# Key stacks zeroed by halves on two engines, ones set later, and five score banks with one value bank

### What is the reference?

```python
# L0: queries from x, keys and values from ctx, 16x16 weights shared by the heads
k = ctx.reshape(B, -1, 16, 16) @ wk;  q = x.reshape(B, -1, 16, 16) @ wq;  v = ctx... @ wv
attn = softmax(where(mask == 0, -1e20, q k^T) / 16)
x = layernorm(attn v @ w_out + b_out + x) * g1 + beta1
x = layernorm(relu(x @ w_ff1 + b_ff1) @ w_ff2 + b_ff2 + x) * g2 + beta2
# L1: pre-norm block
h = layernorm(x) * g + b;  x = x + mha(h, h, h, tgt_mask)      # self-attention
h = layernorm(x) * g + b;  x = x + mha(h, ctx, ctx, None)      # cross-attention
h = layernorm(x) * g + b;  x = x + relu(h @ ff_w1 + ff_b1) @ ff_w2 + ff_b2
```

### What does the change do?

Each lane's key stack is zeroed in two halves, one by VectorE and one by GpSimd, both from the start and for lane 0 first; its semaphore now counts two. GpSimd no longer waits for VectorE's zeroing. The ones of the value tiles are set lane by lane in the step `v0`, and lane 1's constant rows of ones are written in its `rows` step. The cast of the identity moves from the start into the step `mv`. Four dummy products follow the first product of TensorE. The rings of PSUM banks become two dense, five score and one for the value products. The scheduler gets new costs, landing times and priorities, and `late` lets a dense product start 0.45 us ahead of the end of the low part that it reads last. With these the order of steps changes on every engine; the table of priorities is cut here.

```diff
@@ -70,21 +70,21 @@
 PIECES = {"ff1": FF // PIECE, "qkv": 3 * FT * E // PIECE}
 SPLIT_OF = {n: f"qkv{n[1]}" for n in QKV}
 
-WARM_US, WARM_SHARE, WARM_MOST, WARM_FIRST = 0.22, 0.55, 40, 7
-SIZES = {"dense": 2, "score": 4, "probs": 2, "turn": 2}
+WARM_US, WARM_SHARE, WARM_MOST, WARM_FIRST, WARM_NEXT = 0.22, 0.55, 40, 7, 4
+SIZES = {"dense": 2, "score": 5, "probs": 2, "turn": 1}
 
 
 COSTS = {
     "split": [("gpsimd", 1.3)], "load": [("gpsimd", 0.6), ("wire", 1.5), ("dma", 1.0), ("wire", 1.0)],
     "fold": [("tensor", 1.0), ("wire", 0.2), ("scalar", 0.6)], "turns": [("tensor", 0.25), ("wire", 0.2), ("scalar", 0.25)],
-    "mv": [("vector", 2.4)], "m1": [("tensor", 0.55), ("wire", 0.2), ("scalar", 0.6)],
+    "mv": [("vector", 2.7)], "m1": [("tensor", 0.55), ("wire", 0.2), ("scalar", 0.6)],
     "mk": [("vector", 1.2)], "fill": [("scalar", 1.95)],
     "ct": [("scalar", 0.63)], "cl": [("vector", 0.7)],
     "th": [("tensor", 0.5), ("wire", 0.2), ("scalar", 1.03)], "tc": [("vector", 0.52)], "tl": [("vector", 0.75)],
     "q": [("tensor", 1.45), ("wire", 0.2), ("scalar", 0.85)], "ql": [("vector", 0.9)],
     "k": [("tensor", 1.45), ("wire", 0.2), ("scalar", 0.85)], "kl": [("vector", 0.9)],
     "v": [("tensor", 1.45), ("wire", 0.2), ("vector", 0.8)],
-    "v0": [("gpsimd", 1.7)], "rx": [("gpsimd", 1.5)],
+    "v0": [("gpsimd", 2.3)], "rx": [("gpsimd", 1.5)],
     "max": [("tensor", 0.23), ("wire", 0.2), ("vector", 0.61)],
     "ng": [("vector", 0.45)],
     "nm": [("tensor", 0.33), ("wire", 0.2), ("scalar", 0.38)], "sn": [("sync", 0.62), ("wire", 2.1)],
@@ -102,8 +102,8 @@
 
 HELD = [(("ff1",), ("ff2",), TT), (("q",), ("sqh", "sql"), 2), (("k",), ("skh", "skl"), 2)]
 
-LANDS = {("ct", 0, 0): 5.3, ("q", 0, 0): 5.9, ("ct", 0, 1): 6.5, ("q", 0, 1): 6.5, ("mk", 0, 0): 5.8,
-         ("fill", 0, 1): 6.0, ("rows", 0, 0): 7.2, ("skl", 0, 0): 7.2}
+LANDS = {("ct", 0, 0): 5.7, ("q", 0, 0): 6.6, ("ct", 0, 1): 9.5, ("q", 0, 1): 9.5, ("mk", 0, 0): 5.8,
+         ("fill", 0, 1): 6.0, ("rows", 0, 0): 5.8, ("skl", 0, 0): 5.8, ("skh", 0, 0): 6.0}
 
 AFTER = {"ctx0": ("skh", 0, 0), "mask1": ("skh", 0, 0), "x0": ("sql", 0, 1), "rows0": ("sql", 0, 1),
          "w_out": ("sql", 0, 1), "ctx1": ("sql", 0, 1), "x1": ("sn", 0, 0, 1), "ff1_00": ("sn", 0, 0, 1),
@@ -112,57 +112,56 @@
          "rows2": ("split", "qkv1", 0, 5),
          "ff1_10": ("split", "qkv2", 0, 5), "ff1_11": ("split", "qkv2", 0, 5), "ff2_1": ("split", "ff1_11", 0, 3)}
 
-BONUS = {('cl', 0, 0): 55, ('cl', 0, 1): -660, ('ct', 0, 0): 52, ('ct', 0, 1): 63, ('ctx0', 0): 281, ('ctx1', 0): 3,
...
+BONUS = {('cl', 0, 0): 29, ('cl', 0, 1): -85, ('ct', 0, 0): 338, ('ct', 0, 1): 19, ('ctx0', 0): 2, ('ctx1', 0): -93,
...
@@ -176,7 +175,7 @@
     if kind == "load":
         return [("dma", LOAD_US.get(l, 1.4)) if engine == "dma" else (engine, us) for engine, us in COSTS["load"]]
     if kind == "rows" and l < 2:
-        return [("sync", 1.25), COSTS["rows"][1]] if l else [("gpsimd", 1.15), ("wire", 2.5)]
+        return [("sync", 1.25), COSTS["rows"][1]] if l else [("gpsimd", 2.45 if s else 1.15), ("wire", 2.5)]
     if kind in ("max", "exp") and l == 1:
         return [("tensor", 0.46), *COSTS[kind][1:]]
     if x[:2] == ("rs", 0):
@@ -267,6 +266,14 @@
     return [("ff2", 1, s, l)] if kind == "store" else []
 
 
+def late(x):
+
+    kind, l, s = x[:3]
+    if kind in ("q", "k") and l and (kind == "q" or l == 1):
+        return [(("tl", l, s), 0.45)]
+    return [(("tl", 3 * l, s), 0.45)] if kind == "ff1" and not x[3] else []
+
+
 def is_dense(x):
 
     return x[0] in ("turns", "fold", "m1", "q", "k", "v", "nm", "o", "th", "ff1", "ff2")
@@ -360,7 +367,9 @@
     def start(x):
         if any(y in pending for y in needed(x)):
             return None
-        ready = [done[y] for y in needed(x)] + [LANDS.get(x, 0.0)]
+        if any(y in pending for y, us in late(x)):
+            return None
+        ready = [done[y] for y in needed(x)] + [done[y] - us for y, us in late(x)] + [LANDS.get(x, 0.0)]
         for n, (first, last, count) in enumerate(HELD):
             if x[0] in first:
                 if owner.get(n, x[2]) != x[2]:
@@ -636,7 +645,7 @@
         q0_ready = sem("q0_ready")
         start_step = sem("start_step")
         ident_ready = sem("ident_ready")
-        ones_set = sem("ones_set")
+        ones_set = signal("ones_set", 1, kinds("v0"), "gpsimd")
         ones_row = sem("ones_row")
         warm_ready = sem("warm_ready")
         rows_ready = sem("rows_ready")
@@ -723,8 +732,10 @@
             if left:
                 eng.wait_ge(exp_full.sem, left)
             part = "hl".index(kind[2])
-            if l == 0:
-                eng.wait_ge((q_filled if kind[1] == "q" else k_zeroed)[s], 1)
+            if l == 0 and kind[1] == "q":
+                eng.wait_ge(q_filled[s], 1)
+            elif l == 0:
+                eng.wait_ge(k_zeroed[s], HALVES)
             if l == 0 and kind[1] == "k":
                 src, ready = ctxT[:, s], (ctx_hi, ctx_lo)[part]
                 made = ("cl" if part else "ct", 0, s)
@@ -745,7 +756,7 @@
 
         def set_ones(eng, s):
 
-            eng.wait_ge(k_zeroed[s], 1)
+            eng.wait_ge(k_zeroed[s], HALVES)
             for h in range(HALVES):
                 own = HROWS * h + R_ROWS + PARTS * R_MAX
                 eng.dma_start(k_stack[own:HROWS * h + HROWS:PARTS * LOW_ROW, s, h].bitcast(F32),
@@ -796,13 +807,9 @@
             @blk.gpsimd
             def _(pool):
 
+                for s in range(LANES):
+                    nc.gpsimd.memset(k_stack[:, s, 1].bitcast(F32), 0.0).then_inc(k_zeroed[s], 1)
                 nc.gpsimd.memset(minus_half[:], -0.5)
-                pool.wait_ge(k_zeroed[0], 1)
-                nc.gpsimd.memset(k_stack[:, 1].bitcast(F32), 0.0).then_inc(k_zeroed[1], 1)
-                nc.gpsimd.memset(v_ones[:], 1.0).then_inc(ones_set, 1)
-                pool.wait_ge(ones_set, 1)
-                pool.wait_ge(ones_row, 1)
-                set_ones(pool, 1)
                 row_at = {k: slice(RI[ROWS[k][0]], RI[ROWS[k][-1]] + 1) for k in BY_TOKEN}
                 loads = {**{k: (row[:, row_at[k]].rearrange("p r e -> p (r e)"), dram[k].partition_broadcast(P)) for k in BY_TOKEN},
                          **{n: (split_parts(n)[0], dram[n]) for n in SPLITS},
@@ -843,8 +850,11 @@
                     elif kind == "skl":
                         fill_stack(pool, step)
                     elif kind == "rows":
+                        if s:
+                            pool.wait_ge(ones_row, 1)
+                            set_ones(pool, s)
                         pool.wait_ge(rows_ready, 1)
-                        pool.wait_ge(k_zeroed[s], 1)
+                        pool.wait_ge(k_zeroed[s], HALVES)
                         for h in range(HALVES):
                             own = HROWS * h + R_ROWS + PARTS * R_MASK
                             pool.dma_start(k_stack[own:own + 1, s, h].bitcast(F32),
@@ -852,6 +862,8 @@
                                            ).then_inc(k_rows_set[s], 16)
                     elif kind == "v0":
 
+                        nc.gpsimd.memset(v_ones[:, s], 1.0).then_inc(ones_set.sem, 1)
+                        pool.wait_ge(ones_set.sem, ones_set.after(step))
                         wait_input("pool", pool, f"ctx{s}")
                         for t in range(TT):
                             last = nc.gpsimd.tensor_copy(v_ones[:, s, t, :, 0:HD],
@@ -986,14 +998,13 @@
                 nc.vector.memset(warm_in[:], 0.0).then_inc(warm_ready, 1)
 
                 nc.vector.memset(rows[:, ONES].bitcast(F32), 1.0).then_inc(ones_row, 1)
-                nc.vector.memset(k_stack[:, 0].bitcast(F32), 0.0).then_inc(k_zeroed[0], 1)
+                for s in range(LANES):
+                    nc.vector.memset(k_stack[:, s, 0].bitcast(F32), 0.0).then_inc(k_zeroed[s], 1)
 
                 dve.wait_ge(heads_product, 1)
                 nc.vector.tensor_scalar(q0_w[:], pv_ps[:, 0, 0, 0:P], E ** -0.5 / HD ** -0.5, None, ALU.mult
                                         ).then_inc(q0_ready, 1)
 
-                wait_input("dve", dve, "consts")
-                nc.vector.tensor_copy(ident_bf[:], ident).then_inc(ident_ready, 1)
                 for step in BY["vector"]:
                     kind, l, s = step[:3]
                     if is_dense(step):
@@ -1014,7 +1025,8 @@
                         nc.vector.tensor_scalar(rows[:, ZEROS], raw[:, 0:S], 0.0, None, ALU.mult).then_inc(rows_ready, 1)
                     elif kind == "mv":
 
-                        wait_input("dve", dve, "mask1")
+                        wait_input("dve", dve, "consts", "mask1")
+                        nc.vector.tensor_copy(ident_bf[:], ident).then_inc(ident_ready, 1)
                         dve.wait_ge(rows_ready, 2)
                         nc.vector.tensor_copy(mask1[:], mask1_raw.bitcast(U8)).then_inc(mask1_step, 1)
                         dve.wait_ge(mask1_step, 1)
@@ -1232,6 +1244,7 @@
```

(20 more changed lines are left out.)

### What does the profiler show before the change?

The page is one execution under the profiler, slowest core; times in us unless marked ns, Lnnn a source line. Parts: engine busy times, 40 slices in busy tenths (PEclk is TensorE's granted clock), DMA queues, the critical chain, the costliest instruction groups (busy, mean ns, idle before and its releaser), DMA issues.

```text
span 250.3 us, 3929 instructions; the slowest of 8 cores (244.2 to 250.3 us)
## 1 busy us (share of the span) xinstructions
PE 222.6 (89%) x1429; PEld 153.0 (61%) x1429; DVE 153.3 (61%) x324; ACT 89.4 (36%) x182; POOL 84.5 (34%) x138
## 2 busy tenths in 40 slices
PE   5385999988999979687989999989899999999995
PEld 2123466555687969334655757856467557788774
DVE  7914989946424853837758774678945995823101
ACT  5220173465441331111252544720276146540420
POOL 1981024798405990791492000400310002003000
PEclk9567999997999999959999999999999999999999
DMA  4573219650640005524434000330123000000001
GB/s 130 194 229 106 86 50 202 227 174 1 153 151 0 0 3 189 173 79 169 131 128 168 5 5 5 126 128 6 51 82 128 1 3 5 0 3 21 21 3 42
DMA packets 9362, 21.12 MB, mean 84 GB/s; under 512 B 1716, under 2 KB 2660, under 8 KB 9088
## 3 DMA queue, kind: packets, MB, share of 16 engines
q0 software_dynamic: 2896, 10.75, 14.3%
q1 hardware_dynamic: 4400, 6.70, 8.4%
q10 hardware_dynamic: 2048, 3.43, 4.0%
HBM read 10.45 MB, written 0.52 MB: 44 GB/s over the span
## 4 chain that ended last, share of the span: by engine, by line
PE 49%; DVE 19%; issue 16%; DMA 8%; POOL 5%; ACT 3%; ACTq 0%; DVEq 0%; POOLq 0%; SPq 0%
PE dense_ps L1161 11%; PE dense_ps L1347 10%; DVE m_tok L1066 8%; PE score_ps L1207 7%; PE pv_ps L1368 6%; PE score_ps L1193 5%; PE score_ps L1202 4%; DMA q_stack<-nmT 4%; DMA k_stack<-ctxT 3%; PE dense_ps L1328 2%; POOL k_stack L801 1%; DVE k_stack L989 1%; DMA q_stack<-qT 1%; DVE st L1120 1%; POOL rstd L871 1%
## 5 line engine op out<-in xcount | busy, mean ns | idle before, releaser
L1066 DVE TENSOR_REDUCE m_tok<-score_ps 128x2 f32<-128x512 f32 x96 | 59.0, 684 | 20.3 <-PE score_ps L1202 20.2
L980 ACT ACTIVATE probs<-score_ps 128x512 f32<-128x512 f32 x96 | 49.7, 603 | 39.8 <-PE score_ps L1207 39.5
L1202 PE MATMUL score_ps<-k_stack,q_stack 128*128 128x512 f32 x96 | 44.4, 537 | 4.5 <-DMA k_stack<-ctxT 3.5
L1207 PE MATMUL score_ps<-q_stack,k_stack 128*128 128x256 f32 x192 | 40.6, 336 | 2.7 <-DMA q_stack<-nmT 2.5
L871 POOL TENSOR_TENSOR rstd<-vare,minus_half 128x2 f32<-128x2 f32 x10 | 7.5, 752 | 95.4 <-DVE vare L1129 95.4
L1207 PEld LDWEIGHTS score_ps<-q_stack,k_stack 128*128 128x128 f32 x192 | 30.8, 197 | 9.7 <-DMA q_stack<-nmT 3.2
L1214 PE MATMUL dense_ps<-warm_in 128*128 128x512 bf16 x82 | 29.4, 458 | 5.7 <-DVE qT L1038 4.3
L1113 DVE TENSOR_TENSOR y<-dense_ps,res 128x256 f32<-128x256 f32 x20 | 8.5, 425 | 41.2 <-PE dense_ps L1328 20.0
L1347 PE MATMUL dense_ps<-ff_w,hid 128*128 128x256 f32 x128 | 28.5, 380 | 0.4 <-ACT hid L968 0.4
L1202 PEld LDWEIGHTS score_ps<-k_stack,q_stack 128*128 128x128 f32 x96 | 19.4, 207 | 13.9 <-DVE m_tok L1066 6.5
L1347 PEld LDWEIGHTS dense_ps<-ff_w,hid 128*128 128x128 f32 x128 | 24.1, 190 | 4.0 <-issue 0.8
(11 more groups left out here) (99 smaller groups left out, 274.0 us busy)
## 6 DMA issues: line engine op xcount, KB each, us to landing
q_stack<-qT ACTq DMA_DIRECT2D x12, 256.0 KB, 2.5
ff_w<-in_ff POOLq DMA_DIRECT2D x4, 512.0 KB, 6.7
ff_w<-in_ff POOLq DMA_DIRECT2D x2, 1024.0 KB, 6.3
k_stack<-kT SPq DMA_DIRECT2D x16, 128.0 KB, 2.2
q_stack<-qT SPq DMA_DIRECT2D x6, 256.0 KB, 2.8
ff_w<-in_qkv POOLq DMA_DIRECT2D x2, 768.0 KB, 6.1
k_stack<-ctxT SPq DMA_DIRECT2D x8, 128.0 KB, 4.0
row<-in_rows POOLq DMA_DIRECT2D x2, 512.0 KB, 6.0
```

Source lines behind the costliest of these rows:

```text
L980: nc.scalar.activation(probs[:, use % 2, 2 * kt + k::4], score_ps[:, BANK[step]], ACT.Exp, scale=HD ** -0.5).then_inc(probs_ready.sem, 1)
L1066: nc.vector.tensor_reduce(m_tok[:, s, hs, t, j::HSLOTS], score_ps[:, BANK[step]], AX.X, ALU.max).then_inc(max_taken.sem, 1)
L1202: return nc.tensor.matmul(bank_, q_stack[:, s, slot, P * t:P * t + P], k_stack[:, s, :, slot], start=(l != 1), stop=True)
L1207: mm = nc.tensor.matmul(bank_[:, h], k_stack[:, s, h, slot, P * kt:P * kt + P], q_stack[:, s, slot], start=(l != 1), stop=(l != 1 or h == 1))
```

### How long did it take before?

| | before |
|---|---|
| device time, median of 3 | 250.02 us (249.13 to 251.79) |
| profiled execution: its time | 251.85 us |
| its span on the slowest core (core 0) | 250.3 us |
| spans of the other seven cores | 244.2 to 248.8 us |
| mean granted TensorE clock, core 0 and the others | 0.951; 0.971 to 0.979 |
| TensorE busy | 222.6 us (89%), 29.4 us of it in dummy products |
| VectorE, ScalarE, GpSimd busy | 153.3, 89.4, 84.5 us |
| chain that ended last | PE 49%, DVE 19%, issue 16%, DMA 8%, POOL 5%, ACT 3% |

### What was expected?

The prediction took the start as the bound: one serial queue of zeroing, ones, rows and low key parts before lane 0's first score. Its sum was 250.0 - 4.5 + 0.5 = 246.0 us, range 241.5 to 250.5.

### What happened to the run time?

Run time went down by 3.1%.

The kernel after takes 242.72 us (median of 4, 242.06 to 243.24) against 250.91 us for the kernel before on the same chip (249.13 to 253.14): a ratio of 0.969, 95% interval 0.965 to 0.972. The forecast was 246.0 us with a range of 241.5 to 250.5. The direction and the range hold; the gain, 3.1%, is about twice the 1.6% that 246.0 stands for. The ratios in this document leave out one execution of a later run, 260.22 us, in which the cores of one die had a lower granted clock and took longer.

A forecast was written before the change was run, and what follows sets the result against it.

The forecast's parts named there:

- The bound at the start: Before the first score: breaking the serial queue of zeroing, ones, rows and low key parts saves 4.5 us, first score 16.5 to 17.
- The term for the rings: Attention stages: one value bank exposes half of twelve 0.71 us transposes, costing 4 us; the fifth score bank returns about as much.
- The order of steps, 2 us either way: Whole kernel: the new order of steps may move the time 2 us either way.
- 0.5 us on the wrong side: In the sum 250.0 - 4.5 + 0.5 = 246.0: the 0.5 us added to the time after the start's saving.
- The rival: Start and attention: memsets hinder each other, zeroing ends near 9 us, exposed transposes (8.5 us) half returned; about 253 us; slower 0.12.

### Why was the prediction right, and where it fell short?

**The bound at the start was read rightly, and it is the main cause.** I said that lane 0's first score waited for one queue of work: VectorE zeroing lane 0, GpSimd zeroing lane 1, then the ones, the rows and the low key parts. I put the gain of breaking it at 4.5 us, and the sum carried all of it to the end. The first score comes 4.2 us earlier as the median of the cores (20.5 to 16.3). With the new start put into the old kernel, and lane 1's first steps moved behind lane 0's, the time fell from 249.92 to 245.66 us: 4.3 us, more than half of the whole gain. That most of it would reach the end was right too: from the first score to the end the median core took 225.6 us before and 225.7 with the new start alone. With lane 1 moved behind as well it took 226.3, so of those further 1.7 us 1.1 arrived.

**The same term has two parts, and I had credited it to one.** The new start by itself (zeroing by halves, ones and lane 1's rows later, identity cast later, four dummy products more) gives 3.0 us. Its parts were not run one by one; in the kernel after GpSimd is done zeroing and, on the slowest core, sits idle for 4.17 us until the mask rows are ready, so there the zeroing itself is no longer awaited. The rest comes from order: with the new start alone, lane 0's low query part took 7.4 us to land on core 0 while lane 1's key transfers were issued beside it; with lane 1 put behind, 5.8 us. I had said that the stack would then wait on mask rows and query parts, and it did wait on the queries, but I had not priced the transfers against each other. That they slow each other is the reading that fits these times; part of the 1.7 us, 0.2 to 0.6, is an earlier issue.

**The term for the rings failed.** I let the single value bank cost 4 us, twelve transposes of 0.71 us with half exposed, and let the fifth score bank give as much back, so that the two cancelled. With four score banks, the kernel with one value bank took 243.09 us and that with two 244.14 us: no cost. TensorE's order has scores or dense products between one pair of value products and the next, and on all eight cores of the kernel after each transpose ended 0.98 us or more before the next value product. The count of twelve times 0.71 us was read from a duration, without asking whether anything waits for it. The hiding belongs to the new order: in the kernel before, with two banks, a value product started up to 1.0 us ahead of the end of the transpose before it on six cores. The fifth score bank is worth less than the 4 us that I allowed, but it is clear: the maxima products of the cross-attention took 28.1 to 28.2 us from first to last on every core with five banks and 30.5 to 30.6 with four, 2.4 us, and bursts of six of them 1.76 and 2.35.

**The order of steps, 2 us either way, was a guess with no sign.** With the old start and the old rings the new order took 247.79 us against 249.78. That gain lies mostly ahead of the first score (20.5 to 19.4 us); from there on it took 225.7 us against 225.6. With the fifth bank and the single value bank in the same order it took 244.87 us, 2.9 us less. The new rings in the old order were not run, so what they give without the new order is not shown.

**The sum.** Its direction and range held, but not by every term. About 4.2 us before the first score and 2.5 after it give the 6.7 by which the median core's span fell. The 8.2 us between the medians holds more, because the kernel before read 250.91 us in that comparison and 249.8 to 249.9 in the two others, and because its slowest core stood 4.2 us behind the median core in the profiled run, against 1.8 us after. The granted clock explains that difference only in part: this slowest core had 0.97 from its first score on, the lowest of the eight, but the next slowest (248.8 us) had the 0.99 of the median core. The rest is open. My sum lacked the 2.5 us behind the first score, and it put 0.5 us on the wrong side in their place; that 0.5 follows from none of its terms, as 4 us lost and about as much given back leave nothing.

**The rival fell.** The strongest way to a slower kernel that I had named was that the memsets of the two engines hinder each other as a memset and a cast had seemed to. They ran side by side, VectorE's two in 1.76 us each and GpSimd's two in 3.55 us together. Its 253 us was not what its terms give either: no gain at the start and half of 8.5 us make 254.3.

### What carries over to other kernels?

Before a shorter or longer ring of buffers is priced, look for a wait on its release in the chain or in the waits; a duration times a count is a cost only where something stands still for it. For a ring that shrinks, compare when its reader ends with when the next writer starts. When a serial start is broken up, the transfers can move together and become the new limit, as here, so issue all that the first consumer needs ahead of anything for the second. And take stage times from the median of the cores: the slowest core of one execution can carry microseconds that no change of yours will give back.

### What did the runs show of the hardware that was not expected?

- VectorE and GpSimd each cleared 128x2048 float32 at the same time, in 1.76 us and half of 3.55 us, about half of the 3.47 and 3.51 us that 128x4096 took them one after the other. But in the kernel before, a cast of 4x512 elements on VectorE lasted 3.71 us beside GpSimd's memset (5.53 to 9.04 us), and 0.42 us after the change with GpSimd idle. It wasn't alone there: the cast of the identity stood in front of it and lasted nearly as long, so how much of the 3.71 us is a queue behind that one can't be told apart. The step behind it was slow too, beside GpSimd's memset of the ones, where the kernel after needs 0.41 us. Kernel before, core 0:

```profile
5.55 3.57 DVE L996 CAST ident_bf<-consts 128x128 bf16<-128x128 f32 x1
5.67 3.71 DVE L1010 CAST turned<-hid 4x512 f32<-4x512 int32 x1
9.41 1.99 DVE L1012 TENSOR_SCALAR rows<-turned 4x512 fp32r<-4x512 f32 x1
```

  The Trainium skill, in "SBUF — State Buffer", section "Who interferes with whom", says that a VectorE instruction with at most one SBUF input and outside the two-port modes does not contend with GpSimd. The memsets here agree with that, at 1.76 us each; that the casts run in such a mode no run here shows.
- The same transfer into the query stack, of 256 KB, took 5.5 us to land at the start of the kernel before (median of the eight cores, 4.4 to 6.2), 7.0 us with the start alone changed (5.4 to 8.2), 5.9 us with lane 1's steps put behind (5.6 to 6.5) and 5.7 us in the kernel after (4.6 to 7.3), where all transfers of this kind in the kernel have a median of 2.5 to 2.6 us on core 0. With the new start it is these transfers that set the first score: on all eight cores of the kernel after it starts 0.14 to 0.24 us after the last of lane 0's query parts has landed.
